# A statistics pass as a pipeline over single groups, three in flight, in place of rounds of three groups

## The diff under test

The loops over rounds of three groups become loops over steps. At step k TensorE multiplies group k-2 by W2 and group k-1 by W1, does its share of the one-hot tiles, and turns group k; ScalarE does the relu of group k-2 and the copy of group k-1; VectorE prepares group k, makes the one-hot tiles, and takes the statistics of group k-2. The PSUM banks and buffers are the same. The one-hot tiles are spread over 75 steps in place of 25 rounds, the table is made at step 77, and three steps stand between two neighbour sums where one round stood. A function that only names rows is renamed (hidden_rows, now turned_rows).

```diff
@@ -82,16 +82,15 @@
 FIRST = dict(dense=MIXED, mix=0)
 
 COUNTED = [("node", g) for g in range(GD)] + [("base", g) for g in range(GE)] + [("sum", g) for g in range(GE)]
-ROUNDS = [COUNTED[i:i + SU] for i in range(0, len(COUNTED), SU)]
-FREE_ROUNDS = (GD + GE) // SU
-EARLY_ROUNDS = 14
+FREE_STEPS = GD + GE
+EARLY_STEPS = 45
 LEAD = GE
 QUART = TS // 4
-HOT_PER_ROUND = 8
-HOT_ROUNDS = -(-TE // HOT_PER_ROUND)
-
-assert ROWS == BLOCK and BLOCKS <= P and (GD + GE) % SU == 0
-assert EARLY_ROUNDS < HOT_ROUNDS < FREE_ROUNDS <= EARLY_ROUNDS + GE + 4
+HOT_STEPS = 75
+TABLE_STEP = HOT_STEPS + 2
+
+assert ROWS == BLOCK and BLOCKS <= P
+assert EARLY_STEPS < TABLE_STEP < FREE_STEPS <= EARLY_STEPS + SU * GE + 4
 assert PE_FULL * TE == E and REST * T + GD_FULL * ROWS == N and HALF <= P and DENSE_ONLY > 0
...
@@ -446,9 +445,6 @@
         def dense_at(d):
             return d // 2, [(d % 2, P)]
 
-        def stat_no(r, u):
-            return r * SU + u
-
         def stat_rows(kind, g):
             return REST if (kind, g) == ("node", GD - 1) else P
...
@@ -458,8 +454,8 @@
 
         HID_STORES = [hidden_before(len(COUNTED), u) for u in range(SU)]
 
-        def hot_tiles(r):
-            return range(r * HOT_PER_ROUND, min((r + 1) * HOT_PER_ROUND, TE))
+        def hot_tiles(k):
+            return range(min(k * TE // HOT_STEPS, TE), min((k + 1) * TE // HOT_STEPS, TE))
 
         COUNT_ALL = len(COUNTED)
...
@@ -650,29 +646,32 @@
             def agg_group(g):
                 return agg[:, g * W:(g + 1) * W]
 
-            def stat_round(r):
-                for u, (kind, g) in enumerate(ROUNDS[r]):
-                    n = stat_no(r, u)
-                    if kind == "node":
-                        continue
-                    b, rows = n % XB, x_in[n % XB]
-                    late = last[:, g * T:(g + 1) * T].unsqueeze(2).to_broadcast([P, T, D])
-                    dve.wait_ge(st_in[b], 16 * nth_use(n, XB))
-                    if kind == "sum":
-                        stt(rows[:, :], rows[:, :], eps1[:, 0:1], agg_group(g), ALU.mult, ALU.add).then_inc(st_mask, 1)
-                        dve.wait_ge(st_mask, g + 1)
-                    rv = rows[:, :].rearrange("p (t d) -> p t d", d=D)
-                    tt(rv, rv, late, ALU.mult).then_inc(st_x0, 1)
-                if r < HOT_ROUNDS:
-                    for t in hot_tiles(r):
-                        if t >= 4:
-                            dve.wait_ge(hot_used, t - 3)
-                        ts(hot_hi[t % 4][:, :], iota_hi[:, :], block_hi[:, t:t + 1], None, ALU.is_equal)
-                        ts(hot_lo[t % 4], iota_lo[:, :], block_lo[:, t:t + 1], None, ALU.is_equal).then_inc(hot_made, 1)
-                for u, (kind, g) in enumerate(ROUNDS[r]):
-                    n = stat_no(r, u)
+            def prepare(n):
+                kind, g = COUNTED[n]
+                if kind == "node":
+                    return
+                b, rows = n % XB, x_in[n % XB]
+                late = last[:, g * T:(g + 1) * T].unsqueeze(2).to_broadcast([P, T, D])
+                dve.wait_ge(st_in[b], 16 * nth_use(n, XB))
+                if kind == "sum":
+                    stt(rows[:, :], rows[:, :], eps1[:, 0:1], agg_group(g), ALU.mult, ALU.add).then_inc(st_mask, 1)
+                    dve.wait_ge(st_mask, g + 1)
+                rv = rows[:, :].rearrange("p (t d) -> p t d", d=D)
+                tt(rv, rv, late, ALU.mult).then_inc(st_x0, 1)
+
+            def stat_step(k):
+                if k < COUNT_ALL:
+                    prepare(k)
+                for t in hot_tiles(k):
+                    if t >= 4:
+                        dve.wait_ge(hot_used, t - 3)
+                    ts(hot_hi[t % 4][:, :], iota_hi[:, :], block_hi[:, t:t + 1], None, ALU.is_equal)
+                    ts(hot_lo[t % 4], iota_lo[:, :], block_lo[:, t:t + 1], None, ALU.is_equal).then_inc(hot_made, 1)
+                n = k - 2
+                if n >= 0:
                     dve.wait_ge(st_y, n + 1)
-                    dve.bn_stats(ybn[:, n * 6:(n + 1) * 6], bank[2 * u][:, 0:4 * stat_rows(kind, g)]).then_inc(st_done, 1)
+                    dve.bn_stats(ybn[:, n * 6:(n + 1) * 6],
+                                 bank[2 * (n % SU)][:, 0:4 * stat_rows(*COUNTED[n])]).then_inc(st_done, 1)
 
             def neighbours(g):
                 n = GE + g
...
@@ -707,16 +706,19 @@
                     ins = stt(cums[h], cums[h], block_off[0:n, 0:1], marks[h], ALU.add, ALU.mult)
                 step(ins, "table_ready")
 
-            for r in range(EARLY_ROUNDS):
-                stat_round(r)
+            for k in range(EARLY_STEPS):
+                stat_step(k)
+            k = EARLY_STEPS
             for g in range(GE):
                 neighbours(g)
-                if EARLY_ROUNDS + g == HOT_ROUNDS:
-                    table()
-                if EARLY_ROUNDS + g < FREE_ROUNDS:
-                    stat_round(EARLY_ROUNDS + g)
-            for r in range(EARLY_ROUNDS + GE, FREE_ROUNDS):
-                stat_round(r)
+                for _ in range(SU):
+                    if k == TABLE_STEP:
+                        table()
+                    if k < FREE_STEPS:
+                        stat_step(k)
+                        k += 1
+            for k in range(k, FREE_STEPS):
+                stat_step(k)
             dve.wait_ge(summed, TE)
 
             def carry_rows(use, turn):
...
@@ -747,8 +749,8 @@
                 dve.wait_ge(S["carried"], at("carried", use, D))
             carry_rows("neigh", 6)
             add_carry("neigh", vr[2])
-            for r in range(FREE_ROUNDS, len(ROUNDS)):
-                stat_round(r)
+            for k in range(FREE_STEPS, COUNT_ALL + 2):
+                stat_step(k)
             dve.wait_ge(st_done, COUNT_ALL)
...
@@ -1441,28 +1443,32 @@
                     rows = edge_rows(dst_x, g)
                 act.dma_start(x_in[b][0:p, :], rows).then_inc(st_in[b], 16)
 
-            for r, group in enumerate(ROUNDS):
-                for u, (kind, g) in enumerate(group):
-                    n, w = stat_no(r, u), 4 * stat_rows(kind, g)
-                    act.wait_ge(st_turned, n + 1)
-                    act.activation(xT[u][:, 0:w], bank[2 * u][:, 0:w], ACT.Copy).then_inc(st_copied, 1)
-                for u, (kind, g) in enumerate(group):
-                    n, w = stat_no(r, u), 4 * stat_rows(kind, g)
+            for k in range(COUNT_ALL + 2):
+                n = k - 2
+                if n >= 0:
+                    u, (kind, g) = n % SU, COUNTED[n]
+                    w = 4 * stat_rows(kind, g)
                     act.wait_ge(st_hid, n + 1)
                     if n >= SU:
                         act.wait_ge(st_y, n - SU + 1)
                         act.wait_ge(hid_out[u], 16 * hidden_before(n, u))
                     act.activation(aT[u][:, 0:w], bank[2 * u + 1][:, 0:w], ACT.Relu, bias=b1c[:, 0:1],
                                    scale=1.0 if kind == "sum" else eps1[:, 0:1]).then_inc(st_relu, 1)
-                for u, (kind, g) in enumerate(group):
-                    n, w = stat_no(r, u), 4 * stat_rows(kind, g)
-                    if kind != "base":
-                        act.wait_ge(st_relu, n + 1)
-                        act.dma_start(hidden_rows(node_hid if kind == "node" else dst_hid, g)[:, 0:w],
-                                      aT[u][:, 0:w]).then_inc(hid_out[u], 16)
+                n = k - 1
+                if 0 <= n < COUNT_ALL:
+                    u, w = n % SU, 4 * stat_rows(*COUNTED[n])
+                    act.wait_ge(st_turned, n + 1)
+                    act.activation(xT[u][:, 0:w], bank[2 * u][:, 0:w], ACT.Copy).then_inc(st_copied, 1)
                     if n + XB < COUNT_ALL:
                         load_counted(n + XB)
-                if r == HOT_ROUNDS + 1:
+                n = k - 2
+                if n >= 0 and COUNTED[n][0] != "base":
+                    u, (kind, g) = n % SU, COUNTED[n]
+                    w = 4 * stat_rows(kind, g)
+                    act.wait_ge(st_relu, n + 1)
+                    act.dma_start(turned_rows(node_hid if kind == "node" else dst_hid, g)[:, 0:w],
+                                  aT[u][:, 0:w]).then_inc(hid_out[u], 16)
+                if k == TABLE_STEP + 2:
                     act.wait_ge(s_dve, DV["table_ready"])
                     tv = node_table.rearrange("(q c) o -> q (c o)", c=BLOCK)
                     for h in range(2):
...
@@ -1645,41 +1651,42 @@
                              stop=True, skip_group_check=True)
                 return ins
 
-            def stat_round(r):
-                group = ROUNDS[r]
-                for u, (kind, g) in enumerate(group):
-                    n, p = stat_no(r, u), stat_rows(kind, g)
+            def stat_step(k):
+                n = k - 2
+                if n >= 0:
+                    u, w = n % SU, 4 * stat_rows(*COUNTED[n])
+                    pe.wait_ge(st_relu, n + 1)
```

(52 more changed lines are left out.)

## What the kernel has to compute

```python
neigh = segment_sum(h[src], dst, num_segments=100000)      # _L0_gnn_ref
x = (1.0 + eps[0]) * h + neigh
x = relu(x @ W1 + b1) @ W2 + b2
mu = mean(x, axis=0)
var = mean((x - mu) ** 2, axis=0)                          # the statistics
x = relu((x - mu) * rsqrt(var + 1e-5) * gamma + beta)
return h_in + x
...
x = layernorm(x + _L0_gnn_ref(x, ...))                     # every node
x = layernorm(x + _L1_gnn_ref(x, ...))                     # three relational layers over the edges
```

## Where the time went without the edit

| what | us |
|---|---|
| median of 3 runs (lowest to highest) | 3427.33 (3425.93 to 3428.49) |
| the profiled execution, its own time | 3425.77 |
| its span | 3424.0 |
| busy in the span: GpSimd (POOL) | 2422.0 (71%) |
| VectorE (DVE) | 1883.5 (55%) |
| TensorE matmul (PE) | 1771.1 (52%) |
| ScalarE (ACT) | 670.8 (20%) |

### Profiler output for the unedited kernel

How to read it: one execution, slowest core, us unless ns; L and a number is a source line. 1 busy time by engine, 2 the same in 40 slices (tenths; PEclk the granted TensorE clock), 3 DMA queues, 4 the chain that set the end, 5 groups by cost and what they waited for, 6 DMA issues and landing times. The chain is left out here.

```text
span 3424.0 us, 32062 instructions
## 1 busy us (share of the span) xinstructions
PE 1771.1 (52%) x7516; PEld 1256.4 (37%) x7615; DVE 1883.5 (55%) x6697; ACT 670.8 (20%) x1283; POOL 2422.0 (71%) x2387
## 2 busy tenths in 40 slices
PE   0594986751455356766444566644456665443000
PEld 0241433321333235554333455533345554332000
DVE  7763854442666465444666444466644446666331
ACT  0241333320111112222111222211112221111000
POOL 8777777777666326776776777677767776774776
PEclk9997997865666666767777677777766777775555
DMA  5786885321333535453433444343324332221110
GB/s 178 186 270 176 252 262 156 102 86 33 108 108 99 186 129 160 138 145 97 110 86 82 126 145 141 117 104 86 86 86 121 115 108 72 61 62 53 46 46 19
DMA packets 345177, 406.13 MB, mean 119 GB/s; under 512 B 120639, under 2 KB 188188, under 8 KB 344348
## 3 DMA queue, kind: packets, MB, share of 16 engines
q1 hardware_dynamic: 221200, 266.26, 25.2%
q0 software_dynamic: 75264, 49.58, 7.4%
q10 hardware_dynamic: 48524, 88.23, 7.3%
HBM read 266.41 MB, written 183.65 MB: 131 GB/s over the span
## 5 line engine op out<-in xcount | busy, mean ns | idle before, releaser
L1384 POOL DMA_INDIRECT wide<-dst_rows,lidx x744 | 761.5, 1024 | 350.4 <-issue 225.2
L1396 POOL DMA_INDIRECT gath<-msg_rows,addr_i x600 | 615.1, 1025 | 219.5 <-issue 195.6
L1636 PE MATMUL bank<-ident,vr 128*128 128x128 f32 (+1 forms) x392 | 97.7, 398 | 447.6 <-DVE vr L827 447.6
L1431 ACT ACTIVATE lns<-lns,const 128x8 f32<-128x8 f32 (+1 forms) x255 | 75.8, 297 | 1258.1 <-DVE lns L810 1258.1
L965 DVE SCALAR_TENSOR_TENSOR vr<-vr,keep,gath 128x64 f32<-128x64 f32 x597 | 172.3, 289 | 222.3 <-DMA gath<-msg_rows,addr_i 203.6
L1348 POOL DMA_INDIRECT slot_rows<-wide,addr_i x200 | 206.4, 1032 | 111.0 <-issue 55.6
L1411 POOL DMA_INDIRECT out_dram<-vr,last_i x200 | 206.5, 1032 | 98.6 <-issue 60.7
L949 DVE TENSOR_TENSOR ring_d<-bank,inv 128x256 f32<-128x256 f32 x186 | 78.3, 424 | 315.1 <-PE bank L1803 304.6
L1791 PE MATMUL bank<-ident,wide 128*128 128x128 f32 x372 | 85.1, 370 | 302.4 <-DMA wide<-dst_rows,lidx 290.3
L1340 POOL DMA_INDIRECT rec<-node_table,srci x200 | 194.0, 970 | 63.8 <-issue 63.8
L1636 PEld LDWEIGHTS bank<-ident,vr 128*128 128x128 f32 (+1 forms) x392 | 69.1, 205 | 461.3 <-DVE vr L827 455.9
(11 more groups left out here) (279 smaller groups left out, 4386.0 us busy)
## 6 DMA issues: line engine op xcount, KB each, us to landing
xr<-in_x_dram SPq DMA_DIRECT2D x101, 256.0 KB, 4.0
node_hid<-aT ACTq DMA_DIRECT2D x97, 256.0 KB
tile_w<-rel_all SPq DMA_DIRECT2D x248, 97.5 KB
rel_w<-tile_w SPq DMA_DIRECT2D x93, 260.0 KB
wide<-slot_rows SPq DMA_DIRECT2D x93, 256.0 KB
msg_rows<-ring_d SPq DMA_DIRECT2D x93, 256.0 KB, 3.9
xr<-node_hid SPq DMA_DIRECT2D x87, 256.0 KB, 3.7
out_dram<-orow SPq DMA_DIRECT2D x87, 256.0 KB
```

What stands on the lines that cost most here:

```text
L1384: pool.indirect_dma_start(out=wide_flat[b][:, k * D:(k + 1) * D], out_offset=None, in_=dst_rows[l][:, :], in_offset=bass.IndirectOffsetOnA ...
L1396: pool.indirect_dma_start(out=gath[b][:, k * D:(k + 1) * D], out_offset=None, in_=msg_rows[:, :], in_offset=bass.IndirectOffsetOnAxis(ap=a ...
L1636: ins = pe.transpose(dest[:, j * p:(j + 1) * p], rows[0:p, j * P:(j + 1) * P], ident[0:p, 0:p])
```

## On the chip

Change in run time: +0.24%.

| | before | pipeline |
|---|---|---|
| median of 25 runs each (lowest to highest), us | 3425.35 (3420.52 to 3433.06) | 3433.84 (3429.63 to 3439.70) |
| ratio to before, 95% interval | | 1.0024 (1.0018 to 1.0030) |
| span of the profiled execution, us | 3424.0 | 3434.5 |
| its own time, us | 3425.77 | 3436.22 |

What follows compares the result with a forecast made beforehand. The prediction took GpSimd's gathers and lookups to bound the stretch, with the statistics pass 58.9 us in hand. Its terms summed to 0 to -1.5 us, giving 3427 us, range 3420 to 3433 us.

Steps and rivals of the forecast that it cites:

- what sets the end of the stretch: Statistics pass: GpSimd's gathers and 200 lookups set its end, the last starting at 820.1 us; VectorE then waits 58.93 us.
- the 60 to 95 us that were estimated: Statistics pass: share of VectorE's 188.6 us waits for TensorE ahead of bn_stats that overlapping removes, none on the path.
- the list of what could reach the path: Two ways the change could touch GpSimd's path, neighbour sums and table store, summing to 0 to -1.5 us.
- the wait for the neighbour sums: GpSimd's gathers wait for sums VectorE makes between steps: 1.5 us, the most a quicker pass gives back there.
- the time at which the table is stored: Table store before the lookups: issued at 473.9 us, first lookup at 563.6 us, so 89 us in hand.
- The strongest way to the other side: In-order queues make neighbour sums lag the gathers; GpSimd waits 10 to 20 us more, about 3442 us; chance of slower 0.05.

## Afterwards

### Why the prediction was wrong, and what of it was right

**The main cause.** The pipeline made the kernel 0.24% slower (3433.84 against 3425.35 us) because VectorE's instructions in the statistics pass hold up GpSimd's indirect DMA instructions (gathers and lookups by a list of indices), and on the new schedule they hold up more of them, for longer. GpSimd's 400 gathers and 200 lookups, issued one behind the other, set the end of that stretch. Summed over them, the time above the ordinary 0.944 us, counted from 128 us on, where the pass begins, rose from 8.9 to 17.9 us, and the last lookup came 9.1 us later (829.2 in place of 820.1 us). With the preparation of the base and sum groups left out (one scalar_tensor_tensor and one tensor_tensor, or the latter alone, over two inputs in SBUF), the pipeline took 3421.14 us, 3.6 us under the kernel before, at nearly the same density of DMA traffic (0.51 in place of 0.54 between 600 and 660 us); the rounds without it took 3417.61 us, 7.1 us under the kernel before. So of the 8.5 us about 5 come from the preparation, as these two runs show; the other 3.5 us stand in the traces mostly beside the one-hot instructions, which no run left out.

**Right: what sets the end of the stretch.** The prediction said that GpSimd's gathers and lookups do, and that the pass's earlier end would only lengthen VectorE's wait for the looked-up records. The last statistics came 69 us earlier (664.72 in place of 733.49 us), inside the 60 to 95 us that were estimated, and VectorE's wait for the lookups grew from 58.9 to 138.0 us. None of the 69 us reached the end of the program.

**The step that failed: the list of what could reach the path.** The prediction's list named the wait for the neighbour sums (1.5 us) and the time at which the table is stored (89 us in hand), and summed to 0 to -1.5 us. It took the pace of GpSimd's instructions as given, and so put at nothing what VectorE's instructions do to it. That pace is not GpSimd's own: a lookup that started beside a tensor_tensor took 1.21 us in place of 0.94, and with the preparation left out all but three of the 200 lookups stayed under 0.96 us. The term that was missed measured +9.0 us. The kernel before showed it already: its lookups had a median of 944 ns and a longest of 1345, and the prediction did not ask what those long ones ran beside.

**A misread row.** The 1.5 us of waits of GpSimd for the neighbour sums (five of 0.3 us), which the prediction counted as the most that could be won, cost nothing. The ordinary gap before a gather is 0.30 us, and these five had the same gap with a semaphore's name on it. In the pipeline there are thirteen such gaps, 4.0 us in all, again for nothing.

**The strongest way to the other side was named with the wrong mechanism.** The prediction gave +10 to +20 us to neighbour sums that fall behind the gathers. The sums did not fall behind: VectorE waited for the gathers more often than before (21.1 us in sixteen waits inside the sums, where the kernel before shows none). The sign was right, the 8.5 us lie a little under the size, and the reason was another.

**Beside which VectorE instructions.** Lookups and gathers were longer beside the scalar_tensor_tensor and tensor_tensor of the preparation (up to 1.47 us) and beside the one-hot tensor_scalar (up to 1.30 us), and not beside bn_stats, which reads PSUM (0.94 us). The Trainium skill, page "SBUF — State Buffer", section "Who interferes with whom", states that VectorE and GpSimd share a pair of SBUF ports as an exclusive lock, and that a VectorE instruction with two SBUF inputs contends with a GpSimd instruction that reads SBUF. The traces agree for the instructions with two inputs: the indices of these DMAs lie in SBUF, and the lookups were held (1.21 us in place of 0.94). Why the one-hot tensor_scalar, with one tensor and one scalar per partition, lengthens them as well is not shown here. The same section of the Trainium skill infers that tensor_tensor does not stall the making of descriptors; for these indirect DMAs the measurement says that the instruction is held up, and it decides.

**What stays open.** Why the pipeline's schedule costs twice as much is shown in part. With the one-hot tiles and the preparation put back into bursts, as the rounds had them, the kernel took 3427.65 us, 3.5 above the kernel before, and its last lookup came 4.5 of the 9.1 us earlier. The rest is not tied to one part by a run. The traces show how it can come about: in the sum groups a step of the pipeline lasts 2.76 us, two lookups at 1.25 us take 2.50, and each second lookup is lengthened by 0.26 us, 21 times in a row, so that the two engines keep step and every preparation hits. The step is not made long by the hold: with the preparation left out, when nothing is held, bn_stats still starts every 2.76 us (605.04, 607.80, 610.56 us). So GpSimd gains 0.26 us a step, runs into the preparation and is set back by as much. In the rounds' one-hot stretch a round lasts 10.1 us, eight gathers take 10.0, and one in eight is lengthened, by 0.13 us. That the number of hits follows from how the two periods fit is argued from these rows; no run changed the length of a step alone.

### What to carry to other kernels

An engine that sets the end of a stretch can be slowed by another engine's instructions with no semaphore between them; before its pace is taken as fixed, look at its longest instructions (in the kernel before, 1345 ns beside a median of 944) and at what runs beside them. When a part with time in hand is made denser, ask not only when it ends but what its instructions do to the neighbour that has no time in hand. Here the gain of 69 us in the pass was worth nothing, and the hits on GpSimd were what counted: leaving the preparation's instructions out was worth 5.5 us of GpSimd's time before the change and 10.6 us after it.

### What the runs showed of the hardware

An indirect DMA of GpSimd took 0.944 us and a gap of 0.30 us, 1.25 us in all, at a DMA share of 0.51 (between 600 and 660 us with the preparation left out) as at 0.02 (between 750 and 800 us in the pipeline). With VectorE instructions over two SBUF inputs beside it (128x512 float32, 0.69 to 0.75 us) it took up to 1.47 us. What counted was which came first: in the five traces with the preparation, all 158 gathers and lookups that started at least 0.05 us after one of its instructions, with 0.16 us or more of it still to run, ended 0.79 to 0.85 us after it. An instruction that began later did not hold the DMA: the lookup at 612.76 us of the kernel before kept its 0.94 us beside tensor_tensors that ran from 613.12 to 615.00 us. Beside the one-hot tensor_scalar a gather was also held by what began after it: the one at 146.53 us of the kernel before had no VectorE instruction running at its start; it took 1.05 us and ended 0.12 us after a tensor_scalar did. Beside VectorE's bn_stats out of PSUM alone no such DMA was held: 160 such gathers and lookups in the traces before and after took 0.940 to 0.961 us.
